# Row tiles and weight blocks requested in order of need, and transposes kept out of a unit's last two groups

### Which function is being tuned?

```python
x = L0_attn_x                                   # (2, 8192, 2048)
xn = _layernorm(x, axis=-1)
# attention, 16 heads of 128, causal
q = (xn @ Wq + bq).reshape(b, h, t, dh)         # heads cut along the sequence
k = (xn @ Wk + bk).reshape(b, t, h, dh).transpose(0, 2, 3, 1)
v = (xn @ Wv + bv).reshape(b, t, h, dh).transpose(0, 2, 1, 3)
weights = softmax(einsum('bhtd,bhds->bhts', q, k) * scale + mask)
attn = einsum('bhts,bhsd->bhtd', weights, v).transpose(0, 2, 1, 3).reshape(b, t, h * dh) @ Wo + bo
# routed low-rank part
sc = einsum('bth,sh->bts', xn, Wr)              # 32 slots, the best 2 are kept
g = softmax(sc) * top2_mask;  g = g / (g.sum(-1) + 1e-8)
ffn = einsum('bts,btsr,srh->bth', g, einsum('bth,shr->btsr', xn, U), V)
aw = sigmoid(attr @ Wa[0]);  gate = (g @ aw)[..., None]
out = x + attn + ffn * (0.9 + 0.2 * gate)
```

### What does the change do?

The last two groups of every unit carry no transposes: the same sets are spread over the first 14 of 16 groups (over all but two in the V units). GpSimd's program asks for the first row tiles and the blocks of the key and value weights in another order, and waits for earlier ones to land before it asks for more. It waits for U before it loads the output weights. The two small products of the gate (sigmoid of attr and Wa), with their steps on ScalarE and VectorE, move from ahead of the first transposes to groups 3 and 5 of the first unit. In the last head, attention groups 1 and 2 load the output projection's input ahead of the output bias.

```diff
--- before.py
+++ after.py
@@ -84,9 +84,10 @@
         for kind, c, first, m in units:
             ng = 4 * self.sub[c] if kind == "V" else 16
             self.grp0[kind, c] = len(self.groups)
+
             for i in range(ng):
-                self.groups.append((kind, c, i, range(first + i * m // ng,
-                                                      first + (i + 1) * m // ng)))
+                lo, hi = (min(m, x * m // (ng - 2)) for x in (i, i + 1))
+                self.groups.append((kind, c, i, range(first + lo, first + hi)))
         self.units = [(kind, c) for kind, c, *_ in units]
         self.npg = len(self.groups)
 
@@ -531,12 +532,12 @@
                 if G == P.ng - 1 and h + 2 < H:
                     E.wait_ge(s_pv, (h + 1) * P.tph)
                     head_load(h + 2)
+                if h == H - 1 and 1 <= G <= 2:
+                    ac_stored(s - 1)
+                    ac_load(G - 1)
                 if s == P.ngrp - 1:
                     E.wait_ge(s_pv, P.ntl)
                     E.dma_start(out=bo_b, in_=bo_i).then_inc(s_bo, 16)
-                if h == H - 1 and 1 <= G <= 2:
-                    ac_stored(s - 1)
-                    ac_load(G - 1)
                 E.wait_ge(s_oev, s + 1)
                 E.dma_start(out=ac_scr[:, (G * H + h) * 512:(G * H + h) * 512 + w],
                             in_=obt(s % 2)[:, 0:w]).then_inc(s_acs[s % 2], 16)
@@ -575,16 +576,30 @@
                     xq[(t - P.b) * 128:(t - P.b + 1) * 128, :]
                 E.dma_start(out=xrow(t), in_=rows).then_inc(s_x[t % 4], 16)
 
+
             for t in range(4):
                 x_load(t)
-            for cb in range(NVC):
-                w_load(R0, cb, wk, s_w[cb])
+            E.wait_ge(s_x[1], 16)
+            w_load(R0, 0, wk, s_w[0])
+            E.wait_ge(s_x[3], 16)
+            w_load(R0, 1, wk, s_w[1])
+            E.wait_ge(s_w[0], 16)
             for t in range(4, 8):
                 x_load(t)
+            E.wait_ge(s_w[1], 16)
+            w_load(R0, 2, wk, s_w[2])
+            E.wait_ge(s_x[3], 32)
+            w_load(R0, 3, wk, s_w[3])
+            E.wait_ge(s_w[2], 16)
             E.dma_start(out=wrs.rearrange("p (dc s) -> p dc s", s=S),
                         in_=wr_i.rearrange("(dc p) s -> p dc s", p=128)).then_inc(s_wrs, 16)
-            for cb in range(NVC):
-                w_load(R1, cb, wv, s_wv[cb])
+            w_load(R1, 0, wv, s_wv[0])
+            E.wait_ge(s_w[3], 16)
+            w_load(R1, 1, wv, s_wv[1])
+            E.wait_ge(s_wv[0], 16)
+            w_load(R1, 2, wv, s_wv[2])
+            E.wait_ge(s_wv[1], 16)
+            w_load(R1, 3, wv, s_wv[3])
             first = P.b + P.sub[P.nkv]
             for t in range(8, first):
                 x_load(t)
@@ -596,6 +611,7 @@
             E.wait_ge(s_tr, 4 * P.nt)
             E.dma_start(out=us.rearrange("p (dc j) -> p dc j", j=J),
                         in_=u_fl.rearrange("(dc p) j -> p dc j", p=128)).then_inc(s_u, 16)
+            E.wait_ge(s_u, 16)
             for cb in range(NVC):
                 E.wait_ge(s_mm, P.grp0["Q", P.nc - 1] + 4 * (cb + 1))
                 w_load(R0, cb, wo, s_w[cb])
@@ -640,11 +656,6 @@
                                           skip_group_check=True)
                         mm.then_inc(s_rl, 1)
 
-            E.wait_ge(s_cst, 7 * 16)
-            E.matmul(awp[0:1, 0:S], was[:], ats[:], start=True, stop=True).then_inc(s_awm, 1)
-            E.wait_ge(s_awv, 2)
-            E.matmul(awp[:, 128:128 + S], onf[:], aws[:], start=True, stop=True
-                     ).then_inc(s_awm, 1)
             E.wait_ge(s_id, 16)
             for k in range(16):
                 tr_set(k)
@@ -673,6 +684,14 @@
                                       xnt(b)[:, dc * CH: dc * CH + sub * 128],
                                       start=(dc == 0), stop=(dc == DC - 1))
                 mm.then_inc(s_mm, 1)
+                if n == 3:
+                    E.wait_ge(s_cst, 7 * 16)
+                    E.matmul(awp[0:1, 0:S], was[:], ats[:], start=True, stop=True
+                             ).then_inc(s_awm, 1)
+                if n == 5:
+                    E.wait_ge(s_awv, 2)
+                    E.matmul(awp[:, 128:128 + S], onf[:], aws[:], start=True, stop=True
+                             ).then_inc(s_awm, 1)
                 if kind == "V" and i == 1:
                     router_scores(c)
                 for k in sets:
@@ -909,12 +928,6 @@
                     op = E.tensor_tensor(r3(gbf(P)), r3(rt(P, 1)), rb(0), op=ALU.mult)
                 op.then_inc(s_rv, 1)
 
-            E.wait_ge(s_awe, 1)
-            E.tensor_scalar(aws[:], aws[:], 1.0, None, op0=ALU.add).then_inc(s_awv, 1)
-            E.wait_ge(s_awv, 1)
-            E.reciprocal(aws[:], aws[:]).then_inc(s_awv, 1)
-            E.wait_ge(s_awm, 2)
-            E.tensor_copy(awb[:], awp[:, 128:128 + S]).then_inc(s_awv, 1)
             for b in range(2):
                 E.memset(vst(b).rearrange("p (n c) -> p n c", c=129)[:, :, 128:129], 1.0
                          ).then_inc(s_ones, 1)
@@ -927,6 +940,14 @@
                     v_evict(n)
                 for k in sets:
                     set_step(k)
+                if n == 3:
+                    E.wait_ge(s_awe, 1)
+                    E.tensor_scalar(aws[:], aws[:], 1.0, None, op0=ALU.add).then_inc(s_awv, 1)
+                    E.wait_ge(s_awv, 1)
+                    E.reciprocal(aws[:], aws[:]).then_inc(s_awv, 1)
+                if n == 5:
+                    E.wait_ge(s_awm, 2)
+                    E.tensor_copy(awb[:], awp[:, 128:128 + S]).then_inc(s_awv, 1)
                 j = n - P.grp0["Q", P.nkv]
                 if 0 <= j < NRT:
                     router_step(j)
@@ -1056,9 +1077,6 @@
                     in_=pf[n % 4][:, 0:w].rearrange("p (g r) -> p g r", r=8),
                     func=AF.Identity, bias=bqs[:, i:i + 1]).then_inc(s_aev, 1)
 
-            E.wait_ge(s_awm, 1)
-            E.activation(out=aws[:], in_=awp[0:1, 0:S], func=AF.Exp, scale=-1.0
-                         ).then_inc(s_awe, 1)
             for t in range(5):
                 ln_rstd(t)
             for n, (kind, c, i, sets) in enumerate(P.groups):
@@ -1066,6 +1084,10 @@
                     k_evict(n)
                 elif kind == "Q":
                     q_evict(n)
+                if n == 3:
+                    E.wait_ge(s_awm, 1)
+                    E.activation(out=aws[:], in_=awp[0:1, 0:S], func=AF.Exp, scale=-1.0
+                                 ).then_inc(s_awe, 1)
                 for k in sets:
                     if k % 4 == 2 and k // 4 + 1 < P.nt:
                         ln_rstd(k // 4 + 1)
```

### Where does the old version spend its time?

One profiled execution on the slowest core, in us unless ns is written; L12 is line 12 of the kernel. 1 busy time (PEld: TensorE's weight loads), 2 busy tenths in 40 slices (PEclk: granted clock), 3 DMA queues, 4 the chain that ended last, 5 costly groups with the idle time before them and its releaser, 6 DMA issues.

```text
span 3259.5 us, 56204 instructions; the slowest of 8 cores (3123.4 to 3259.5 us)
## 1 busy us (share of the span) xinstructions
PE 3037.5 (93%) x21699; PEld 1693.8 (52%) x21699; DVE 845.1 (26%) x1929; ACT 1184.8 (36%) x1503; POOL 65.6 (2%) x85
## 2 busy tenths in 40 slices
PE   1799999999999999999999998999989999999997
PEld 0344444444554444454466666666666665444443
DVE  2203222223115333311222222222222222333332
ACT  0110100100201222221388888888888882000000
POOL 1000000000000000000000000000000000000000
PEclk9999999999999999999999999999999999999999
DMA  9922322231563332339511112111121132444432
GB/s 149 173 68 53 85 78 59 78 84 46 127 126 59 96 91 59 84 87 247 161 53 53 53 53 92 55 55 53 53 89 58 54 119 82 152 178 161 162 137 96
DMA packets 132479, 311.38 MB, mean 96 GB/s; under 512 B 10179, under 2 KB 104932, under 8 KB 120420
## 3 DMA queue, kind: packets, MB, share of 16 engines
q1 hardware_dynamic: 85588, 237.12, 20.5%
q0 software_dynamic: 46608, 70.39, 14.1%
HBM read 259.91 MB, written 117.96 MB: 116 GB/s over the span
## 4 chain that ended last, share of the span: by engine, by line
PE 71%; ACT 20%; issue 3%; DMA 3%; DVE 1%; another core or an unknown queue 1%; ACTq 0%; SPq 0%; DVEq 0%; POOLq 0%
PE acc L670 26%; ACT mem L1093 20%; PE acc L662 13%; PE scp L784 13%; PE scp L723 6%; PE acc L745 4%; PE scp L780 3%; PE acc L706 3%; PE scp L615 2%; DMA mem<-xb 1%; DMA ac_scr<-mem 0%; DMA ems<-e_mat 0%; DMA mem<-xo_scr 0%; PE scp L636 0%
## 5 line engine op out<-in xcount | busy, mean ns | idle before, releaser
L1093 ACT ACTIVATE mem<-scp 128x1024 bf16<-128x1024 f32 x1088 | 966.2, 946 | 138.4 <-PE scp L723 116.0
L670 PE MATMUL acc<-mem 128*128 128x512 bf16 (+1 forms) x4096 | 890.3, 374 | 18.4 <-DVE mem L835 11.0
L745 PE MATMUL acc<-mem 128*128 128x129 bf16 x7936 | 635.3, 221 | 41.3 <-DVE mem L980 38.4
L723 PE MATMUL scp<-mem 128*128 128x512 bf16 (+1 forms) x2640 | 609.7, 327 | 49.5 <-ACT mem L1093 47.7
L745 PEld LDWEIGHTS acc<-mem 128*128 128x128 bf16 x7936 | 529.6, 98 | 223.3 <-issue 52.6
L670 PEld LDWEIGHTS acc<-mem 128*128 128x128 bf16 x4096 | 394.3, 98 | 441.0 <-issue 28.3
L784 PE MATMUL scp<-mem 128*128 128x512 bf16 x1984 | 448.4, 379 | 0.0
L662 PE MATMUL acc<-mem 128*128 128x512 bf16 x1984 | 438.3, 379 | 0.0
L784 PEld LDWEIGHTS scp<-mem 128*128 128x128 bf16 x1984 | 194.2, 98 | 234.1
L662 PEld LDWEIGHTS acc<-mem 128*128 128x128 bf16 x1984 | 191.5, 98 | 219.8
L723 PEld LDWEIGHTS scp<-mem 128*128 128x128 bf16 x2640 | 190.3, 97 | 147.9 <-issue 86.3
(11 more groups left out here) (63 smaller groups left out, 802.8 us busy)
## 6 DMA issues: line engine op xcount, KB each, us to landing
mem<-xb SPq DMA_DIRECT2D x31, 1024.0 KB, 7.0
out<-mem SPq DMA_DIRECT2D x31, 1024.0 KB, 4.8
mem<-v_scr SPq DMA_DIRECT2D x16, 999.8 KB, 7.1
mem<-xb POOLq DMA_DIRECT2D x31, 512.0 KB, 7.3
mem<-xq POOLq DMA_DIRECT2D x31, 512.0 KB, 6.2
mem<-kt_scr SPq DMA_DIRECT2D x16, 992.0 KB, 5.0
mem<-qu_scr SPq DMA_DIRECT2D x16, 992.0 KB, 9.3
v_scr<-mem SPq DMA_DIRECT2D x28, 516.0 KB, 4.5
```

The lines of the kernel that those rows point to most:

```text
L670: mm = E.matmul(pf[n % 4][:, 0: sub * 128], wblk(R0, i // 4)[:, dc * 512 + (i % 4) * 128: dc * 512 + (i % 4 + 1) * 128], xnt(b)[:, dc * CH ...
L723: mm = E.matmul(scp[n % 2][:, col: col + nb * 128], kth(P, b)[:, k * 128:(k + 1) * 128], qth(P, b)[:, q0: q0 + nb * 128], start=True, stop ...
L745: mm = E.matmul(o_acc(s, q), ptp(n)[:, c0: c0 + 128], vth(P, h % 2)[:, k * 129:(k + 1) * 129], start=(k == 0 and q % 2 == 0), stop=(k == s ...
L1093: E.activation(out=ptp(n)[:, 0:w], in_=scp[n % 2][:, 0:w], func=AF.Exp, bias=-C_SHIFT, scale=SCALE).then_inc(s_ex, 1)
```

### How long did it take before?

| what | value |
| --- | --- |
| time, median of 3 runs | 3259.97 us |
| profiled execution, its own time | 3261.18 us |
| its span, core 0 (the slowest) | 3259.5 us |
| spans of cores 1, 2, 3 | 3148.9, 3123.4, 3235.5 us |
| spans of cores 4, 5, 6, 7 | 3249.9, 3150.2, 3126.0, 3231.8 us |
| TensorE busy | 3037.5 us (93%) |
| VectorE busy, ScalarE busy | 845.1 us (26%), 1184.8 us (36%) |
| waits of TensorE for VectorE's copy of transposes, before transposes (L615) | 58.4 us in 9 waits, longest 30.0 us |
| moved in 0-20, 20-40, 40-60, 60-80 us | 125, 167, 157, 156 GB/s |
| moved in 80-100, 100-120, 120-140, 140-160 us | 183, 173, 185, 150 GB/s |
| moved in 160-200, 200-240 us | 108, 40 GB/s |
| TensorE busy in 60-80 and in 140-160 us | 0.47 and 3.01 us of 20 |

### What was expected?

The prediction took TensorE, busy for 93% of the slowest core's span, as the bound, with transfers ruling the opening stretch. Its terms summed as 3260 + 5.5 - 13 + 2 = 3254.5 us; it predicted 3254 us, range 3240 to 3270.

### Faster or slower?

The edit hardly moved the run time (-0.33%).

The change takes 3250.99 us (median of 6) against 3260.53 us, a ratio of 0.9967, 95% interval 0.9952 to 0.9983. The medians, 9.5 us apart, are over all executions; the ratio is of the fast ones alone, without those in which the cores of one die ran at a lower granted clock, and their medians, 3249.05 and 3259.97 us, are 10.9 us apart. In the profiled executions the span of core 0 went from 3259.5 to 3248.7 us.

A forecast was written before the change was run, and what follows sets the result against it.

The forecast's parts named there:

- The early start worth nothing: Opening stretch: first key unit starts some 25 us earlier, but this becomes a longer wait before 166 us; worth nothing.
- Two groups behind the wait: First key unit's last two groups follow the wait for tile 8: 2 x 3.64 us less about 1.7, plus 5.5 us.
- The unit starts: Later projection units: starts lose their wait for the last transposes' copy, 15.2 us in 14 waits; 13 us taken as gone.
- Transfers asked for a few at a time: Load queues: asking for few transfers at once may leave the queues short at moments, plus 2 us.
- The way to a slower time: Opening loads: queues thin between blocks, tile 8 lands 10% later, second key unit starts 16 us later still; about 3270 us.
- The way to a clearly better time: Opening loads: tile 8 comes sooner than bytes ahead say; at most the 25 us wait before 168 us goes, 3230 us.

### Why the prediction held

The main cause of the outcome: TensorE no longer waits at the start of 14 projection units (key units 2 to 7 and all eight query units). There the first group waited for VectorE's copy of the last transposes; with the last two groups of each unit free of transposes the stretch from value unit 0 to the end of the projections fell from 1254.6 to 1237.1 us, by 17.5 us. The spread alone made the kernel 17 us faster (ratio 0.9946, 0.9927 to 0.9965), the new order of loads with the moved gate products alone nothing that can be told (0.9991, 0.9981 to 1.0002).

**The early start worth nothing: right.** The forecast said that key unit 0, with tile 4 ahead of half the key weights, would start some 25 us sooner and that this would turn into a longer wait. It started at 56.06 instead of 81.61 us, and the wait before unit 0's last transposes grew from 24.64 to 58.50 us. Two things made the wait. Tile 8 was asked for behind the value weights in both kernels, at 99.7 us before and at 138.7 us in the change, and landed at 165.9 and 166.9 us: the bytes ahead of it counted, not when it was asked for. Up to 160 us 25.9 MB had moved before and 25.4 MB in the change. The Trainium skill ("DMA: Bandwidth & Descriptors", "Two DMAs through the same engine are not ordered") says that within one queue of one DMA engine the descriptors start in order; the traces agree, as tile 4 landed at 77.8 us behind all four key blocks, and at 52.2 us where only two stood ahead of it. And VectorE works in program order: tile 8's statistics (166.93 us) stand ahead of the copy (168.13 us) that tile 7's last transposes (168.68 us) need. With tile 8 asked for ahead of the value weights, the same change took 3186.1 us (ratio 0.9771), value unit 0 starting at 172.7 instead of 232.6 us. That shows that the landing of tile 8 held the start; this kernel was tried only with the new order.

**Two groups behind the wait: right, a little too large.** Unit 0's last two groups now stand behind the transposes that wait for tile 8; the forecast priced them at plus 5.5 us. From tile 8's statistics to value unit 0 it took 62.1 us before and 65.7 us in the change. On core 0 it was 65.4 to 65.8 us in the three profiles with the new spread in unit 0 and tile 8 in its old place, and 60.5 to 62.1 us in the four without: means 65.6 and 61.1, so plus 4.5 us. Putting unit 0's old spread back into the change gave 60.5 us and 3240.8 us in all. The forecast took 3.64 us a group, a mean that had a slow start in it. From 120 to 160 us, with TensorE idle, the granted clock was 0.50 in the change, which is 1.2 GHz; after the wait its first 7 matmuls started 0.43 us apart and the rest 0.22 us, so that 32 matmuls at full pace are 6.9 us, less 1.8 us of copy that they hide: 5.1 us. In the profile of the kernel before it was the first 14 matmuls that started 0.43 us apart, 1.5 us more of slow start, which is why this pair of profiles differs by 3.6 us only. That 1.2 GHz is the idle level is what the Trainium skill says too ("TensorE: Matmul & The Clock Gate", "What's actually happening").

**The unit starts: right in kind, too small.** The forecast said that every unit began with such a wait; it was 14 of them, and the value units had none. The rows told 15.2 us in these 14 waits, of which 13 were taken as gone; 17.5 us went. That was the mis-sized term. First, all of the waits went, also the 7.3 us that the profile put down to ScalarE's evictions. Second, a wait's row holds only the idle time, not what the break does to the overlap on both sides of it: from the transposes to the next group it was 1.28 us at a query boundary and 0.22 us inside a unit, 1.06 us lost where the row told 0.89. Over the 14 starts these spacings alone lost 17.6 us, so no other effect is needed. Measured from mark to mark the loss is 17.5 / 14 = 1.25 us a start, against 1.09 by the rows.

**Transfers asked for a few at a time, plus 2 us: not seen.** Tile 8's statistics began at 162.7 us before and at 162.8 and 164.0 us in two profiles of the change (means of the six cores 0, 1, 2, 4, 5 and 6; cores 3 and 7 were at 170 to 175 us), and the single cores scatter over 159 to 168 us in the change. The way to a slower time, a landing 10% later, did not come.

**The way to a clearly better time** was priced at no more than 25 us, the wait of the kernel before. Taken by asking for tile 8 earlier it gave 65 us over the change, since by then the wait was 58.5 us, and unit 0's early start came into its own. What tile 8's place is worth without the new order of the other loads no run shows.

**The loads of the output projection** were left out of the forecast. They matter on the cores with two attention groups per head: core 3 waited 12.1 us for the routed part's stored products before and not at all in the change, and the stretch behind the first routed product fell by 14.6 us, of 34 us in all (22.5 us were the unit starts). As core 0 and core 4 set the time, this is worth nothing here. With these loads, the new order and the gate but the old spread of the transposes core 3 fell by 12.8 us (3235.5 to 3222.7).

The sum was 3254.5 us and the time 3251. Two errors point the same way: 4.5 us too little gain at the unit starts, and 3 us too much loss before them (5.5 and 2 us forecast, 4.5 us measured). In the profiled pair 1 us of landing and 2 us in the attention and output stages took part of it back. Over eight profiles, with and without parts of the change, this last stretch was 1772.5 to 1779.2 us on core 0, so the 2 us are within its scatter. That the forecast came within 3.5 us is in part luck: core 0's span differed by 9 us between two executions of the change.

What stays open: by their ratios the two parts alone sum to 20 us, while the change gives 11 and 12 us in two measurements (0.9967 and 0.9964) with intervals of about 5 us either way. Leaving unit 0's spread as it was brought the new order to 0.9943, which is 7 to 8 us, but made no difference with the old order (0.9945 against 0.9946), although the stretch shortened by some 5 us in both. So only the new order and the new spread of unit 0 together are slower than the rest, by a few us that the intervals don't rule out as noise. No stretch of core 0's traces shows where they would be lost, beyond the scatter of tile 8's landing and of the last stretch.

### What carries over to other kernels?

A faster start is worth what the next thing in the same queue allows: follow each engine in program order to the transfer that it will want next, count the bytes asked for ahead of it, and move that one. Here one tile of 512 KB ahead of 8 MB of weights was worth 65 us on top of the new order, and reordering everything else was worth nothing without it. Keep work with a round trip through another engine off the last steps of a unit, but not where that work waits for data: there the steps that now follow it are pushed behind the wait too. Price such a round trip by the spacing of starts at the boundary against that inside, not by the wait's row alone.

### What was not expected of the hardware?

A stretch in which TensorE waits for nothing repeats to the hundredth: value unit 0 to the routed part took 1237.13 us on core 0 in the change, in its repetition and with tile 8 ahead. The landing of a tile behind 20 MB of loads does not: the same program had it at 166.9 and at 161.4 us on core 0 in two executions, which is half of the change's gain. And where two signals come together, the row of a wait can name the wrong one: 7.3 us stood under ScalarE's evictions (at one boundary that eviction ended at 1139.96 us and VectorE's copy at 1139.92), but the program waits there for the copy, and all of it went when the copies came earlier.
